# A spectral mixing layer and a row scan in one kernel: a new front, and a scan in chunks of two rows

**Profiler page.** One profiled execution on the slowest core, in us unless ns is written; L12 is line 12 of the kernel. 1 busy time (PEld: TensorE's weight loads), 2 busy tenths in 40 slices (PEclk: granted clock), 3 DMA queues, 4 the chain that ended last, 5 costly groups with the idle time before them and its releaser, 6 DMA issues.

```text
span 3576.4 us, 106202 instructions
## 1 busy us (share of the span) xinstructions
PE 3284.8 (92%) x38156; PEld 1625.1 (45%) x38156; DVE 2546.7 (71%) x4789; ACT 2072.0 (58%) x4100; POOL 56.5 (2%) x96
## 2 busy tenths in 40 slices
PE   6988888873775999999999999999999999999998
PEld 2333333332662544444444444445444544544454
DVE  4555555540723888888888888888888888888886
ACT  5555555533552666666666666666666666666664
POOL 1000000010000000000000000000000000000000
PEclk9999999985886999999999999999999999999999
DMA  9999999985787888888888888888888888888884
GB/s 378 361 368 371 356 370 370 363 181 73 155 183 195 232 241 235 235 238 239 233 237 240 236 234 241 237 233 236 241 236 232 241 239 234 235 242 235 233 239 142
DMA packets 1283852, 896.06 MB, mean 251 GB/s; under 512 B 118064, under 2 KB 1232176, under 8 KB 1250480
## 3 DMA queue, kind: packets, MB, share of 16 engines
q1 hardware_dynamic: 1280384, 887.05, 82.4%
q0 software_dynamic: 3120, 3.76, 0.3%
HBM read 584.43 MB, written 306.18 MB: 249 GB/s over the span
## 4 chain that ended last, share of the span: by engine, by line
PE 78%; DMA 13%; SPq 5%; DVE 2%; issue 2%; ACT 0%; DVEq 0%; ACTq 0%
PE ps L572 37%; PE ps L534 15%; DMA arena<-in_x_dram 11%; PE ps L593 9%; PE ps L417 7%; PE ps L551 7%; SPq L291 2%; SPq L307 1%; SPq L256 1%; SPq L325 1%; PE ps L489 1%; PE ps L506 1%; DMA row_spectra<-arena 1%; DVE arena L780 1%; PE ps L440 0%
## 5 line engine op out<-in xcount | busy, mean ns | idle before, releaser
L572 PE MATMUL ps<-arena,conv_w 64*64 64x512 f32 x12288 | 1419.0, 589 | 4.2 <-issue 4.2
L693 ACT ACTIVATE arena<-ps,bias 128x512 f32<-128x512 f32 x1024 | 702.6, 688 | 921.6 <-PE ps L572 887.6
L934 DVE SCALAR_TENSOR_TENSOR arena<-ps,neg_bias,arena 128x512 f32<-128x512 f32 x1022 | 767.2, 751 | 412.5 <-PE ps L572 361.0
L572 PEld LDWEIGHTS ps<-arena,conv_w 64*64 64x64 f32 x12288 | 561.7, 132 | 763.7 <-issue 730.8
L947 DVE TENSOR_TENSOR arena<-ps,arena 128x512 f32<-128x512 f32 x1024 | 655.0, 681 | 4.1 <-PE ps L593 4.1
L534 PE MATMUL ps<-arena,tables 64*64 64x512 f32 x4096 | 564.7, 622 | 40.9 <-DVE arena L924 38.2
L648 ACT ACTIVATE arena<-arena 128x512 f32<-128x512 f32 x640 | 410.3, 647 | 317.0 <-DMA arena<-in_x_dram 308.7
L417 PE MATMUL ps<-arena,tables 128*64 128x512 f32 x2048 | 491.6, 632 | 108.6 <-DMA arena<-in_x_dram 108.6
L593 PEld LDWEIGHTS ps<-tables,arena 64*128 64x128 f32 x8192 | 335.2, 138 | 418.5 <-issue 418.5
L709 ACT ACTIVATE arena<-ps,norm 128x256 f32<-128x256 f32 x1024 | 493.2, 568 | 3.7 <-PE ps L551 3.7
L593 PE MATMUL ps<-tables,arena 64*128 64x64 f32 x8192 | 448.2, 229 | 2.1 <-DVE arena L947 1.4
(11 more groups left out here) (70 smaller groups left out, 1030.1 us busy)
## 6 DMA issues: line engine op xcount, KB each, us to landing
arena<-in_x_dram SPq DMA_DIRECT2D x256, 1024.0 KB, 8.9
arena<-in_x_dram SPq DMA_DIRECT2D x1024, 256.0 KB, 4.3
out_dram<-arena SPq DMA_DIRECT2D x512, 256.0 KB, 3.3
out_dram<-arena SPq DMA_DIRECT2D x1024, 128.0 KB, 2.3
row_spectra<-arena SPq DMA_DIRECT2D x16, 2048.0 KB, 22.1
arena<-row_spectra SPq DMA_DIRECT2D x128, 256.0 KB, 2.7
arena<-in_L_conv_W_dram SPq DMA_DIRECT2D x32, 128.0 KB, 4.6
arena<-modes_out SPq DMA_DIRECT2D x32, 128.0 KB, 4.4
```

What stands on the lines that cost most here:

```text
L572: last = nc.tensor.matmul(ps[4 + g][to:to + 64, :], conv[rows, m, :], moving(g, m)[rows], start=(m == 0), stop=(m == 2))
L693: nc.scalar.activation(r[g][t_slot % 2], ps[4 + g][:, :], ACT.Relu, bias=bias[:, 0:1]).then_inc(r_done, 1)
L934: nc.vector.scalar_tensor_tensor(u[g][:, :, :, 1:P + 1], ps[4 + g][:, :].rearrange("p (a q j) -> p a q j", a=2, q=2), neg_bias[:, 0:1], gx ...
```

**Starting point.**

| what | before |
|---|---|
| median of 3 runs | 3579.93 us |
| profiled execution: time, span | 3577.93 us, 3576.4 us |
| busy, share of the span: TensorE, weight loads, VectorE, ScalarE | 92%, 45%, 71%, 58% |
| 0 to 740 us: TensorE busy, granted clock, DMA share, GB/s | 631.41 us, 0.94, 0.93, 368 |
| 740 to 850 us, the same | 64.15 us, 0.69, 0.60, 73 |
| 850 to 1000 us, the same | 92.05 us, 0.76, 0.81, 147 |
| 1000 to 1090 us, the same | 52.12 us, 0.80, 0.86, 189 |
| 1290 to 3570 us, the same | 2270.34 us, 1.00, 0.82, 233 |

**Reference program.**

```python
def _L0_conv_ref(x, W):                       # W: (32, 32, 32, 32)
    xf = jnp.fft.rfft2(x, axes=(1, 2))
    low = xf[:, :modes, :modes, :]            # 32 x 32 modes
    out_low = jnp.einsum('bxyc,xycd->bxyd', low, W.astype(xf.dtype))
    out_f = jnp.pad(out_low, ...)
    return jnp.fft.irfft2(out_f, s=(h, w), axes=(1, 2))

def _mvcnn_down(inputs, w, b):                # one row after the other, down the image
    def step(carry, row):
        x = row + carry
        r = jax.nn.relu(conv_row(x) + b)      # 5 taps along the row, 32 -> 32 channels
        return (r, r)
    _, out_rows = lax.scan(step, init, rows)

x = x + _L0_conv_ref(_gn(x), L0_conv_W)       # _gn: group norm, 16 groups of 2 channels
x = x + _L1_conv_ref(_gn(x), L1_conv_w, L1_conv_b)
```

**Modification.** In the front, three tile buffers take the place of two; the images' modes stand on both halves of the partitions; the mixing goes by the mode of the image's columns (kx), into one bank a turn with one eviction instead of four, and its results are laid out so that they come back in rows of 4 KB. The row spectra are made by 64x64 matmuls without the zero halves, for 128 image rows a unit, in six banks, with four staging slots and 1 KB pieces in DRAM. With EARLY = 8 and UNITS = 8 all units are made ahead of the scan, and the code for pieces inside the scan is not used. The scan's chunks are two rows, the lead of its stages is three and five instead of five and nine, and its synthesis runs in eight matmuls of 256 columns instead of four of 512. The loops of every engine are written out.

```diff
-    CH = 4
+    CH = 2
+    VCH = 8
+    VR = 128
+    UNITS = 2 * (H // VR)
+    EARLY = 8
+    VSLOTS = 4
+    T_AHEAD, Y_AHEAD = 3, 5
...
-        tile = [region(32 * s, 8 * HH)... for s in range(2)]
+        tile = [region(16 + 32 * s, 32)... for s in range(3)]
...
-            for k in range(8):
+            for kx in range(M):
                 for q in range(4):
...
+                    sp.dma_start(spec[32 * q:32 * q + 32, kx * 256:(kx + 1) * 256].rearrange("c (k d) -> c k d", k=8),
+                                 spec_w[kx, 8 * q:8 * q + 8].rearrange("k c d -> c k d")).then_inc(spec_in[kx // 4], 16)
...
             for e in range(16):
...
-                wait(pe, o_copied, e - 1)
-                for kx in range(16):
+                wait(pe, o_copied, e - 3)
+                for n in range(16):
+                    kx, k = 2 * e + n // 8, n % 8
+                    at = C * (8 * kx + k)
                     for q in range(4):
                         rows = slice(32 * q, 32 * q + 32)
-                        last = nc.tensor.matmul(ps[4 * (e % 2) + q][32 * q:32 * q + 16, C * kx:C * (kx + 1)],
-                                                XC[rows, :, 16 * e + kx], spec[rows, at:at + C],
+                        last = nc.tensor.matmul(ps[e % 4][32 * q:32 * q + 16, C * n:C * (n + 1)],
+                                                XC[rows, :, M * k + kx], spec[rows, at:at + C],
...
-                    nc.tensor.matmul(ps[n % 4][:, 0:VH], LV[i % 2][:, :, d],
-                                     idft_h[:, VH * half:VH * (half + 1)],
-                                     start=True, stop=True).then_inc(v_done, 1)
+            def row_idft(n, k, banks):
+                hb, pp = divmod(n, 2)
+                for d in range(4):
+                    for x in range(2):
+                        for s in range(2):
+                            to = 64 * (s ^ x)
+                            rows = slice(64 * s, 64 * s + 64)
+                            ins = nc.tensor.matmul(ps[banks[x]][to:to + 64, VR * d:VR * (d + 1)],
+                                                   LV[rows, 2 * pp + x, :, 4 * k + d],
+                                                   idft_h[rows, VR * hb:VR * (hb + 1)], start=True, stop=True)
+                ins.then_inc(v_done, 1)
...
-                        ins = nc.tensor.matmul(ps[g][64 * half:64 * half + 64, :], idft_w[rows, at:at + 64],
-                                               Vc[slot % 4][rows, :], start=True, stop=True)
+                for e in range(2):
+                    for half in range(2):
+                        for g in range(G):
...
+                            ins = nc.tensor.matmul(bank[:, :, :, e, :], idft_w[rows, at:at + 64],
+                                                   Vc[v % 2][rows, :, row:row + CH, :], start=True, stop=True)
...
+            for n in range(EARLY):
+                for k in range(8):
+                    for x in range(2):
+                        if not (x == 1 and k % 2 == 1):
+                            copy_piece(n, k, x, 2 * ((8 * n + k) % 3) + x)
```

More of the change, by code:

```diff
@@ L80, in tables @@
     put("ones", every, np.ones((P, P)))
-    rows = slice(0, 64)
     wide = np.ones((1, P))
@@ L85, in tables @@
     dc[0] = 1
-    put("dc", rows, dc * wide)
-    put("cross", rows, np.tile(2 * twice / N, 2)[:, None] * wide)
-    put("power", rows, np.tile(np.where(k == 0, 0.5, 2.0) / N, 2)[:, None] * wide)
     p0 = np.zeros((64, 1))
     p0[0], p0[M] = 0.5 / N, -0.5 / N
-    put("power0", rows, p0 * wide)
+    for name, column in (("dc", dc), ("cross", np.tile(2 * twice / N, 2)[:, None]),
+                         ("power", np.tile(np.where(k == 0, 0.5, 2.0) / N, 2)[:, None]), ("power0", p0)):
+        put(name, every, np.tile(column * wide, (2, 1)))
     group = (p % 32) // 2
@@ L148, in region @@
             return arena[:, kb * KB:(kb + size_kb) * KB]
[L151 to L154, removed]
+        X = region(0, 16).rearrange("p (b n) -> p b n", b=BG)
+        tile = [region(16 + 32 * s, 32).rearrange("p (hh n) -> p hh n", hh=HH) for s in range(3)]
@@ L245, in _ @@
             sp.dma_start(T[:, :], tab).then_inc(tables_in, 16)
[L247 to L264, removed]
-            for k in range(8):
+            for n in range(B * TILES):
+                if n >= 3:
+                    sp.wait_ge(squared, 2 * (n - 2))
+                    sp.wait_ge(z_copied, 2 * (n - 2))
+                for hh in range(HH):
+                    sp.dma_start(tile[n % 3][:, hh, :], x_tiles[n // TILES, n % TILES, hh]).then_inc(tile_in[n % 3], 16)
+            sp.wait_ge(squared, 2 * (B * TILES - 2))
+            sp.wait_ge(z_copied, 2 * (B * TILES - 2))
+            for kx in range(M):
                 for q in range(4):
[L267 to L271, removed]
+                    sp.dma_start(spec[32 * q:32 * q + 32, kx * 256:(kx + 1) * 256].rearrange("c (k d) -> c k d", k=8),
+                                 spec_w[kx, 8 * q:8 * q + 8].rearrange("k c d -> c k d")).then_inc(spec_in[kx // 4], 16)
             for part in range(2):
@@ new lines, in _ @@
+            for n in range(2):
+                store_row_spectra(n)
+            load_spectra(0)
+            load_spectra(1)
+            for n in range(2, EARLY):
+                store_row_spectra(n)
+            load_chunk(2)
+            load_chunk(3)
+            for t in range(H):
+                if t >= 1:
+                    store_row(t - 1)
+                if t % CH == 0 and t // CH + 4 < CHUNKS:
+                    load_chunk(t // CH + 4)
+                if t % VCH == 0 and t // VCH + 2 < H // VCH:
+                    load_spectra(t // VCH + 2)
+                piece = piece_at(t - 1)
+                if piece is not None and piece[1] == 7:
+                    store_row_spectra(piece[0])
@@ L372, in _ @@
+            store_row(H - 1)
+            for slot in range(4):
+                sp.wait_ge(stored[slot], 16 * (1 + slot % 2) * (H // 4))
         @block.gpsimd
@@ L443, in column_dft, with behind @@
                 last.then_inc(coldft_done, 1)
-            def behind(b, i, first):
-                if first and i < 4:
+            def behind(b, i):
+                if b == 0 and i < 4:
                     return
@@ L450, in behind @@
                     column_dft(b - 1, 0, 1)
-                if i == 4 and not first:
+                if i == 4 and b > 0:
                     column_dft(b - 1, 1, 1)
@@ L457, in behind @@
                     column_dft(prev, sub, 0)
-            def forward(b, first):
+            for b in range(B):
                 for i in range(TILES):
                     row_dft(b, i)
-                    behind(b, i, first)
-            forward(0, True)
-            with pe.Fori(1, B) as b:
-                forward(b, False)
+                    behind(b, i)
             for i in range(4):
-                behind(B, i, False)
-            column_dft(B - 1, 1, 1)
-            pe.wait_ge(sums_ready, 1)
-            nc.tensor.matmul(ps[0][:, 0:16 * B], table("ones"), sumsq[:, :], start=True, stop=True)
-            nc.tensor.matmul(ps[1][:, 0:C * B], table("dc", 0, 64),
-                             X[0:64].rearrange("k b (c m) -> k b c m", m=M)[:, :, :, 0],
-                             start=True, stop=True).then_inc(sums_done, 1)
+                behind(B, i)
+                if i == 1:
+                    pe.wait_ge(sums_ready, 1)
+                    nc.tensor.matmul(ps[0][:, 0:16 * B], table("ones"), sumsq[:, :],
+                                     start=True, stop=True).then_inc(sums_done, 1)
+            column_dft(B - 1, 1, 1)
+            pe.wait_ge(x_copied, 2 * B)
+            for h in range(2):
+                wait(pe, half_summed, h)
+                ins = nc.tensor.matmul(ps[1][:, C * BG * h:C * BG * (h + 1)], table("dc", 64 * h, 64 * h + 64),
+                                       X[64 * h:64 * h + 64].rearrange("k b (c m) -> k b c m", m=M)[:, :, :, 0],
+                                       start=True, stop=True)
+                ins.then_inc(half_summed if h == 0 else sums_done, 1)
             pe.wait_ge(xc_scaled, 1)
@@ new lines, in early_unit @@
+            def early_unit(n):
+                pe.wait_ge(lv_signed, n % 2 + 1)
+                for k in range(8):
+                    turn = 8 * n + k
+                    if turn >= 3:
+                        m = divmod(turn - 3, 8)
+                        pe.wait_ge(v_copied_act, v_act(*m))
+                        wait(pe, v_copied_dve, v_dve(*m))
+                    row_idft(n, k, (2 * (turn % 3), 2 * (turn % 3) + 1))
+            for n in range(EARLY - 1):
+                early_unit(n)
@@ new lines, in _ @@
+            pe.wait_ge(sums_ready, 2)
+            for h in range(2):
+                rows = slice(64 * h, 64 * h + 64)
+                at = slice(C * BG * h, C * BG * (h + 1))
+                wait(pe, half_summed, 2 * h)
```

(230 more changed lines are left out.)

482 lines of the change are left out of this document (170 added, 312 removed).

**Predicted.** Before the scan it took transfers, then a chain of short stages, to bind the kernel; in the scan, TensorE. Sum: 3580 - 15 - 85 - 20 - 5 + 15 = 3470 us, 8 times in 10 between 3395 and 3560.

**After the run.** Faster: a run takes 3.4% less time than it did.

The kernel after takes 3457.41 us (median of 4 runs, 3451.3 to 3460.06) beside 3581.25 us for the kernel before on the same chip: a ratio of 0.9657, 95% interval 0.9636 to 0.9679. The profiled span is 3453.9 us in place of 3576.4 us.

What follows compares the result with a forecast made beforehand.

Steps and rivals of the forecast that it cites:

- three terms of the sum: Forecast changes: front 20 and 5 us off, mixing 15 us off, row spectra 85 us off, scan 15 us added.
- small gaps: Front: transfers have small gaps, which the third tile buffer may fill, taking 20 us off.
- earlier statistics: Front: the earlier statistics may take 5 us off.
- Mixing and the way to the row spectra: From 785 to 890 us: mixing stays bound by many tiny matmuls, modes return in long rows, 15 us off.
- 105 us: Length the forecast gave to mixing and the way to the first row-spectra matmul, 785 to 890 us.
- missing zero halves: Row spectra: 64x64 tiles drop the zero halves, one reason for about 160 us in place of 246 us.
- fewer evictions: Row spectra: evictions become 96 on ScalarE of twice the size, part of the 85 us off.
- four slots and longer pieces: Row spectra: four slots and longer pieces keep the stores going, part of the 85 us off.
- the forecast's point on the first rows: Way into the scan: the scan's first rows are in ahead of time, part of the 85 us off.
- weight loads do not shrink: Row spectra: TensorE's strided weight loads, 125.7 us before, do not shrink, so the stage stays at about 160 us.
- eight short synthesis matmuls: Scan: same columns but twice the weight loads add 0.03 us a step, 15 us in all.

**Why the prediction was right, and where only in sum.**

The forecast was 3470 us, with a range of 3395 to 3560; measured are 3457 us. Direction and size came out, but three terms of the sum were far off and cancelled: the first pass gave 45.5 us more than forecast, mixing and the scan took 39.3 us back, and the row spectra gave 6.3 us more. That the total came so close is luck.

**The main cause.** The kernel became faster because the front became shorter in two places. First pass: 70.5 us, of which 67.6 us come back when the third tile buffer alone is taken away (3525 us in place of 3457). Row spectra: the way from their first matmul to the first convolution fell from 265.3 to 174.0 us, by 91.3 us. Of these, 43.8 us come back when the stores are put back to 512-byte pieces and to 64 partitions each (217.8 us): 7.6 us for the pieces, 36.2 us for the partitions. The other 47.5 us no run took back; the traces show where they lie, below.

**First pass: right mechanism, size off by three.** The prediction took 20 us off for "small gaps" between transfers and 5 us for earlier statistics. With two buffers the DMA engines were busy 0.93 of the first 690 us and moved 369 GB/s, with three 0.99 and 399 GB/s. The share of 0.93 stood in the table of before, and filling it up would have given about 52 us (0.07 of 740). The last tile landed 66.6 us earlier with three buffers than with two. The earlier statistics gave nothing: from the end of the last column transform to the scaling it took 10.1 us before and takes 10.5 us now.

**Mixing and the way to the row spectra: wrong.** The prediction took 15 us off, because the modes come back from DRAM in long rows. Measured by the first matmul, this stretch grew from 86.0 to 92.9 us. The forecast read 105 us from a piece of the chain (889.88 us) that is not the first row-spectra matmul; that one starts at 871.0. Mixing itself takes the same time. From the end of the scaling to the store of its result it was 63.8 us before and is 62.9 us now; in both kernels TensorE runs a stretch of 128 matmuls with their 128 weight loads and then waits, as the chain of the kernel after shows:

```profile
740.68 1.91 PE ps L484 x128
742.59 1.82 issue
744.41 1.90 PE ps L484 x127
746.31 1.41 issue
```

From the landing of the stored result to the first row-spectra matmul it was 11.3 us before and is 18.3 us now: the first matmul waits for 16 loads of 128 KB in place of 8. The chain of the kernel before, then of the kernel after, with the last store of the result:

```profile
852.07 7.61 DMA modes_out<-arena
```

```profile
780.63 8.50 DMA modes_out<-arena
```

**Row spectra: near in size, but the largest cause was not in the forecast.** The forecast took 85 us off and 91.3 us were measured. Its reasons were the missing zero halves, fewer evictions, four slots and longer pieces that keep the stores going, and the scan's first rows loaded ahead of time. What a run shows to be the largest part, 36.2 us for stores that cover 128 partitions in place of 64, it did not name. Longer pieces are worth 7.6 us. That the stage depends on staging room is shown, since with two slots of 2 MB it took 217.0 us and the kernel 3506 us; but the four slots hold 8 MB together, as the two of before did, so no gain by them is shown.

Of the 47.5 us that no run took back, 31.7 lie behind the last row-spectra matmul. From its end to the first convolution it took 64.0 us before, 25.1 us after, and 32.3 us with the stores put back. Here the forecast's point on the first rows fits the trace, though no run tried it alone: in the kernel before SyncE issues these rows from 1068 us on, between its last stores of row spectra, and VectorE waits 35.5 us for them; in the kernel after they are issued from 804.5 us on, ahead of all the stores. The chain of the kernel before, in which SyncE's loads of mixed modes (L291) also stand between stores, with VectorE's row from 757 to 1130 us:

```profile
990.56 10.81 SPq L291
...
1068.23 11.56 SPq L325
...
1097.59 11.24 SPq L325
```

```profile
L921 DVE TENSOR_TENSOR arena<-ps,arena 128x512 f32<-128x512 f32 x7 | 4.8, 692 | 46.3 <-DMA arena<-in_x_dram 35.5 <-PE ps L534 10.9
```

The kernel after:

```profile
804.52 14.55 SPq L337 DMA_DIRECT2D arena<-in_x_dram  x4
```

The last 15.8 us lie between the first and the last row-spectra matmul, which took 201.3 us before and 185.5 us with the stores put back. The 64x64 matmuls, the larger evictions and the loads that no longer stand between the stores were not separated there. The forecast held that weight loads do not shrink; they fell from 125.7 to 81.8 us, and what that is worth in the stage was not tried.

One part of the change costs time in this stage. The strided loads of the mixed modes for the statistics are now issued by ScalarE, ahead of its evictions. They hold its queue from 789 to 830 us, and TensorE stands still for 19.8 us at its fourth turn of row spectra (seen in the trace, not tried in a run):

```profile
789.15 41.33 ACTq L670 DMA_DIRECT2D arena<-modes_out  x16
831.66 13.72 PE L498 MATMUL ps<-tables,arena 64*64 64x128 f32 x352 [19.84 <-ACT arena L676]
```

**Scan: the step was right, the stream of instructions was missed.** The forecast gave eight short synthesis matmuls 0.03 us more a step, 15 us in all. The median step grew by 0.004 us. Yet the scan lost 32.4 us. In the kernel after, 46 steps together last 37.3 us too long, where 3 steps and 1.9 us did before; some 5 us came back at the end, behind the start of the last step. In these steps TensorE waits for its instructions, as the landings of the 16 KB instruction blocks show: between 1000 and 3410 us it stands still 19 times for more than 0.3 us, 19.8 us in all, and each time it goes on 1.28 to 1.64 us after such a block has landed. The rest of the 37.3 us leaves no such gap in the trace, and that it has the same cause is not shown.

A step has 144 matmul and weight-load records in place of 128. Over all profiled executions that bear on it:

| kernel | records a step | chunk of row spectra | steps over 4.9 us, excess | first convolution to the end |
|---|---|---|---|---|
| before | 128 | 256 KB | 3, 1.9 us | 2440.1 us |
| after, four matmuls of 512 columns | 128 | 512 KB | 22, 7.5 us | 2440.8 us |
| after, 512-byte pieces | 144 | 256 KB | 17, 10.6 us | 2446.2 us |
| the same, stores from 64 partitions | 144 | 256 KB | 28, 23.5 us | 2459.2 us |
| after | 144 | 512 KB | 46, 37.3 us | 2472.5 us |
| after, two tile buffers | 144 | 512 KB | 43, 40.8 us | 2476.3 us |
| after, two staging slots | 144 | 512 KB | 38, 41.3 us | 2477.3 us |

With 128 records the scan keeps its length, whichever chunk is read; with 144 it grows. With the four matmuls of 512 columns the kernel takes 3421 us, with the 512-byte pieces, which halve the chunk, 3434 us. So the added records are what the loss needs. Chunks of 512 KB go with a larger loss than chunks of 256 KB, but two runs with the same scan program differ by 13.0 us, so what the chunks add is less sure, and why (the length of their lines, the size, or the moment of issue) stays open.

In the scan a 16 KB block comes every 8.2 us on average in the kernel after and every 9.1 us in the kernel before. The Trainium skill, page "Advanced Engine Details and Errata", section ISA Cache, states that a line holds 16 KB, or 256 instructions; the profile's queue of instruction packets agrees in size, 354 packets with 5.80 MB.

**What to carry to other kernels.**

Where a stage is all loads, the DMA share that is missing to 1 is what another buffer can give back: read it from the windows and multiply. Here that gives 52 us (0.07 of 740), and 67.6 us were measured. In this store stage the partitions that one transfer covers (36.2 us) and the staging room (43.0 us when it was cut to two slots) counted for more than the size of the pieces (7.6 us). Before a new number of slots is credited, compare the bytes that they hold. Where TensorE's chain is full, more and shorter matmuls can cost time by their instructions even when their columns are the same: look for "issue" on PE in the chain, and compare the steps that are longer than the median.

**What the runs showed that was not expected.**

- A 512-byte packet of a store took 27.4 ns when the transfer covered 128 partitions, and 34.2 to 36.1 ns when it covered 64.
- Cutting the row spectra in smaller pieces made the kernel faster (ratio 0.9615 beside 0.9657), since the scan became 26.4 us shorter in the profiled executions, against a loss of 7.6 us in the stage of the row spectra.
- The lead of a chunk of two rows is short: one load issued a step later made VectorE wait 191.3 us in 56 places.
